# Earlier row statistics, an earlier root step and moved products in a fused token, attention and FFN kernel

### Which function is being tuned?

```python
def _layernorm(x, axis=-1, eps=1e-05):
    m = jnp.mean(x, axis=axis, keepdims=True)
    v = jnp.var(x, axis=axis, keepdims=True)
    return (x - m) / jnp.sqrt(v + eps)
...
        # tok: codebook 2048 x 256, hidden 1024, index x is 8 x 512
        quantized = jnp.take(codebook, index, axis=0)
        h = jax.nn.gelu(jnp.einsum('bmd,dh->bmh', quantized, W1) + b1)
        rec = jnp.einsum('bmh,ho->bmo', h, W2) + b2
...
        # attn: 16 heads of 64, 4 key/value heads, causal, with an ALiBi term
        att = jnp.einsum('bhqd,bhkd->bhqk', q, k) / np.float32(np.sqrt(D))
        att = att + jnp.exp(alibi_log_slopes)[None, :, None, None] * rel[None, None]
        att = jnp.where(mask[None, None], att, -jnp.inf)
        m = jnp.max(att, axis=-1, keepdims=True)
        e = jnp.exp(att - m)
        att = e / (1.0 + jnp.sum(e, axis=-1, keepdims=True))
        out = jnp.einsum('bhqk,bhkd->bhqd', att, v)
        return out @ Wo
...
        # ffn: 256 -> rank 64 -> 1024 -> rank 64 -> 256
        P = jnp.einsum('bsd,dr->bsr', x, U1)
        H = jax.nn.gelu(jnp.einsum('bsr,rf->bsf', P, V1) + b1)
        Q = jnp.einsum('bsf,fr->bsr', H, U2)
        return jnp.einsum('bsr,rd->bsd', Q, V2) + b2
...
    h = tok(x)
    h = h + attn(_layernorm(h))
    h = h + ffn(_layernorm(h))
```

### What does the change do?

The four `bn_stats` of the second norm leave `norm_front` and run one by one, each behind the VectorE addition of its projection tile `w`. What is left of `norm_front` (aggregation and the variance) runs at j = 6 instead of j = 7. The four small instructions after GpSimd's power become `norm_root` and run at j = 8; the scaling `norm_back` stays at j = 9. The halves of the next tokens, `x` at j = 7, go behind the first `exps` on ScalarE and behind the last `least_of` on VectorE. The second transpose of the norm, `y` 1, moves from behind the third unit of slot 10 to between the units of slot 11; `d` 0 moves from behind the third unit of slot 15 to between the units of that slot. The arithmetic and the number of instructions on tiles stay as they are.

```diff
@@ -568,10 +568,12 @@
     out = [] if s < EARLY else queries_and_keys(s)
     if i + 1 < B and j == 7:
         out.append(("x", i + 1, 0))
-    if i >= 1 and j == 8 + LAG:
-        out.append(("y", i - 1, 0))
+    if i >= 1 and j in (8 + LAG, 9 + LAG):
+        out.append(("y", i - 1, j - 8 - LAG))
     if 1 <= i < B and j == 1 + LAG:
         out.append(("w", i - 1, 0))
+    if i >= 1 and j == 13 + LAG:
+        out.append(("d", i - 1, 0))
     return out
 
 
@@ -583,8 +585,6 @@
         b = i - 1
         if b < B - 1 and 1 + LAG < j < 1 + LAG + NT:
             out.append(("w", b, j - 1 - LAG))
-        if j == 8 + LAG:
-            out.append(("y", b, 1))
         if j == 9 + LAG:
             out.append(("u", b, 0))
         if j == 10 + LAG:
@@ -593,7 +593,7 @@
                 out += [("g", b, m - 4), ("g", b, m - 3), ("f", b, m), ("f", b, m + 1)]
             out += [("g", b, m) for m in range(4, KF)]
         if j == 13 + LAG:
-            out += [("d", b, 0), ("d", b, 1)]
+            out.append(("d", b, 1))
     return out
 
 
@@ -888,12 +888,12 @@
 
                     act.activation(spare[:, :], ident[:, 0:1], ACT.Gelu_apprx_tanh)
                 for use in first(s):
-                    if use[0] != "k":
+                    if use[0] not in "kx":
                         high(*use)
                 if s < ALL:
                     exps(s, 0)
                 for use in first(s):
-                    if use[0] == "k":
+                    if use[0] in "kx":
                         high(*use)
                 for m in range(1, NT - 1):
                     if s < ALL:
@@ -954,11 +954,6 @@
                 dve.wait_ge(v_step, done[0])
 
             def norm_front(name):
-                src = h[:, name[1] % 3, :, :]
-                dve.wait_ge(h_added, NT * (name[1] + 1))
-                for t in range(NT):
-                    ins = dve.bn_stats(stats[:, t, :], src[:, t, :])
-                step(ins)
                 stepped()
                 for t in range(NT):
                     ins = dve.bn_aggr(mv[:, t, :], stats[:, t, :])
@@ -966,8 +961,7 @@
                 stepped()
                 dve.tensor_scalar(var[:, :], mv[:, :, 1], EPS, None, ALU.add).then_inc(var_done, 1)
 
-            def norm_back(name):
-                src = h[:, name[1] % 3, :, :]
+            def norm_root(name):
                 dve.wait_ge(guess_done, norm_no[name])
                 step(dve.tensor_tensor(tmp[:, :], guess[:, :], guess[:, :], ALU.mult))
                 stepped()
@@ -976,6 +970,9 @@
                 step(dve.tensor_scalar(tmp[:, :], tmp[:, :], -0.5, 1.5, ALU.mult, ALU.add))
                 stepped()
                 step(dve.tensor_tensor(guess[:, :], guess[:, :], tmp[:, :], ALU.mult))
+
+            def norm_back(name):
+                src = h[:, name[1] % 3, :, :]
                 stepped()
                 if name[1] >= 1:
                     dve.wait_ge(y_full, KD * name[1])
@@ -1026,6 +1023,8 @@
                 if kind == "w":
                     dve.wait_ge(w_full, NT * n + m + 1)
                     dve.tensor_tensor(h[:, n % 3, m, :], c_bank[:, 0:DIM], h[:, n % 3, m, :], ALU.add).then_inc(h_added, 1)
+                    dve.wait_ge(h_added, NT * n + m + 1)
+                    step(dve.bn_stats(stats[:, m, :], h[:, n % 3, m, :]))
                 if kind == "y":
                     dve.wait_ge(y_high, KD * n + m + 1)
                     dve.tensor_tensor(y_lo[:, m, :], y_bank[m], y_hi[:, m, :].bitcast(F32), ALU.subtract).then_inc(y_low, 1)
@@ -1068,20 +1067,17 @@
                     for use in queries_and_keys(s - 1):
                         low(*use)
                 for use in first(s):
-                    if use[0] not in "ky":
-                        low(*use)
-                for use in second(s - 1):
-                    if use[0] == "y":
+                    if use[0] in "qwy" and use != ("y", i - 1, 0):
                         low(*use)
                 if s < ALL:
                     least_of(s, 3)
                 for use in first(s):
-                    if use[0] == "k":
+                    if use[0] in "kxd":
                         low(*use)
                 if (s - LAG) % 2 == 0 and 2 + LAG <= s <= ALL + LAG:
                     o_rest((s - 2 - LAG) // 2)
                 for use in first(s):
-                    if use[0] == "y":
+                    if use == ("y", i - 1, 0):
                         low(*use)
                 for use in second(s - 1):
                     if use[0] == "g":
@@ -1089,8 +1085,10 @@
                 for use in second(s):
                     if use[0] not in "yg" and s >= EARLY:
                         low(*use)
-                if i >= 1 and j == 5 + LAG:
+                if 1 <= i < B and j == 4 + LAG:
                     norm_front(("y", i - 1))
+                if i >= 1 and j == 6 + LAG:
+                    norm_root(("y", i - 1))
                 if i >= 1 and j == 7 + LAG:
                     norm_back(("y", i - 1))
```

### What does the profiler show before the change?

One profiled execution on the slowest core, in us unless ns is written; L12 is line 12 of the kernel. 1 busy time (PEld: TensorE's weight loads), 2 busy tenths in 40 slices (PEclk: granted clock), 3 DMA queues, 4 the chain that ended last, 5 costly groups with the idle time before them and its releaser, 6 DMA issues.

```text
span 933.2 us, 16997 instructions
## 1 busy us (share of the span) xinstructions
PE 869.8 (93%) x5660; PEld 681.8 (73%) x5660; DVE 615.8 (66%) x1907; ACT 724.9 (78%) x1622; POOL 558.7 (60%) x471
## 2 busy tenths in 40 slices
PE   6999978999999998999999999999899999999997
PEld 5888956777866786578767876787667866787585
DVE  4565637777685769576848685767767685768434
ACT  6754338998689869896889788877988689869843
POOL 6000058789576867577657767585759576757530
PEclk9999999999999999999999999999999999999999
DMA  9333350001000200020000100010001000000000
GB/s 258 80 113 113 114 181 23 2 1 57 2 1 1 80 1 2 1 70 10 1 1 27 55 1 1 24 58 1 1 24 58 2 1 1 23 2 1 1 24 23
DMA packets 23605, 33.56 MB, mean 36 GB/s; under 512 B 2608, under 2 KB 20176, under 8 KB 23520
## 3 DMA queue, kind: packets, MB, share of 16 engines
q1 hardware_dynamic: 19760, 19.01, 6.4%
q0 software_dynamic: 3760, 13.48, 5.1%
HBM read 17.80 MB, written 14.68 MB: 35 GB/s over the span
## 4 chain that ended last, share of the span: by engine, by line
PE 53%; ACT 14%; DVE 11%; issue 6%; POOL 2%; DMA 0%; DVEq 0%; POOLq 0%; ACTq 0%
PE ps L1207 13%; PE ps L1404 13%; PE ps L1388 9%; PE ps L1375 6%; ACT probs L823 6%; DVE probs L995 5%; PE ps L1376 4%; ACT turned_sb L830 4%; PE ps L1355 4%; POOL probs L784 2%; ACT q_both L840 1%; ACT k_hi L845 1%; PE ps L1349 1%; DVE stats L960 1%; DVE q_both L1016 1%
## 5 line engine op out<-in xcount | busy, mean ns | idle before, releaser
L784 POOL TENSOR_SCALAR probs<-probs,sums 128x512 f32<-128x512 f32 (+2 forms) x384 | 476.2, 1254 | 207.5 <-DVE sums L1002 206.7
L995 DVE CUSTOM_DVE_ANT_0 probs<-ps,causal,slope 128x512 f32<-128x512 f32 (+3 forms) x512 | 267.2, 547 | 155.9 <-PE ps L1376 154.2
L823 ACT ACTIVATE probs<-probs 128x513 f32<-128x513 f32 (+3 forms) x512 | 283.7, 556 | 33.5 <-DVE probs L995 26.4
L830 ACT ACTIVATE turned_sb<-ps 128x1280 f32<-128x1280 f32 x128 | 157.2, 1228 | 56.0 <-PE ps L1388 55.3
L1375 PE MATMUL ps<-k_hi,q_both 128*128 128x512 f32 (+3 forms) x512 | 179.7, 351 | 12.0 <-DVE probs L995 10.2
L1404 PE MATMUL ps<-turned_sb,token_rows 128*64 128x512 f32 (+3 forms) x1024 | 152.0, 438 | 16.9 <-ACT turned_sb L830 16.9
L1388 PE MATMUL ps<-ident,probs 128*128 128x128 f32 x1280 | 161.6, 273 | 0.3
L1376 PE MATMUL ps<-k_lo,q_both 128*128 128x512 f32 (+3 forms) x512 | 152.8, 324 | 0.0
L1404 PEld LDWEIGHTS ps<-turned_sb,token_rows 128*64 128x64 f32 x1024 | 75.2, 136 | 102.0 <-issue 84.5
L1388 PEld LDWEIGHTS ps<-ident,probs 128*128 128x128 f32 x1280 | 143.0, 141 | 1.6 <-POOL probs L784 1.3
L1375 PEld LDWEIGHTS ps<-k_hi,q_both 128*128 128x128 f32 x512 | 96.5, 189 | 48.0 <-DVE probs L995 21.6
(11 more groups left out here) (226 smaller groups left out, 1464.8 us busy)
## 6 DMA issues: line engine op xcount, KB each, us to landing
out_dram<-token_rows SPq DMA_DIRECT2D x7, 512.0 KB, 2.9
token_table<-made SPq DMA_DIRECT2D x4, 768.0 KB, 4.0
rows<-in_L_tok_codebook_dram SPq DMA_DIRECT2D x4, 512.0 KB, 9.8
w_f<-in_L_tok_W_dram SPq DMA_DIRECT2D x8, 256.0 KB, 5.4
early_rows<-made SPq DMA_DIRECT2D x4, 512.0 KB, 3.0
early_values<-xn SPq DMA_DIRECT2D x4, 512.0 KB, 3.0
token_table<-xn SPq DMA_DIRECT2D x4, 512.0 KB, 4.8
wo_f<-in_L_attn_Wo_dram POOLq DMA_DIRECT2D x1, 1024.0 KB, 11.0
```

The source lines that it names most:

```text
L784: ins = pool.tensor_scalar(at, at, recip[:, s % P_RING, q:q + 1], None, ALU.mult)
L823: act.activation(at, at, ACT.Exp, bias=least, scale=-1.0, accum_out=sums[:, s % P_RING, q:q + 1]).then_inc(exped, 1)
L830: act.activation(turned_sb[:, s % 2, :], turn_ps, ACT.Copy).then_inc(moved, 1)
L995: dve.tensor_tensor_reduce(out=probs[:, s % P_RING, start:end], in0=bank(unit % 2)[:, UNIT_AT[q]:UNIT_AT[q] + P * (q + 1)], in1=causal[:, ...
```

### How fast was the old version?

| what | value |
|---|---|
| time, median of 3 runs | 934.6 us |
| profiled execution: its time, and the span of its trace | 935.0 us, 933.2 us |
| TensorE matmul busy (PE) | 869.8 us, 93% |
| VectorE busy (DVE) | 615.8 us, 66% |
| ScalarE busy (ACT) | 724.9 us, 78% |
| GpSimd busy (POOL) | 558.7 us, 60% |
| chain that ended last, by engine | PE 53%, ACT 14%, DVE 11%, issue 6% |
| granted TensorE clock | 0.996 of full |

### What was predicted before the run?

The prediction took TensorE, busy 93% of the span, to bound the kernel, with ScalarE almost as full. Its terms, 7 + 6 - 3.5, gave about 9.5 us less: 925 us, with a range of 919 to 931 us.

### Did it help?

The kernel now needs 1.4% less time.

The change takes 921.22 us, the median of 4 runs (920.52 to 921.5), against 934.58 us of the kernel before in the same runs. The ratio is 0.9856, with a 95% interval of 0.9839 to 0.9873, so 13.4 us less. The profiled execution has a span of 918.7 us (933.2 us before).

The account below looks back on a forecast made before the run.

Parts of the forecast that it names:

- The main cause, the norm: Slots 8 to 10: scaled rows ready about 1.2 us sooner, TensorE's wait shrinks; 1.0 us a sequence, 7 us in all.
- the limit that it gave: Behind transpose y 0: the product needs ScalarE's move, ending at 461.2, so about 1.3 of the 1.46 us come free.
- The gaps between the units: Slots 11 and 15: y 1 and d 0 fill TensorE's 0.44 and 0.43 us waits for minima; 6 us over 7 sequences.
- The loss for the late y 1: Slot 11: u waits behind three minima, ScalarE stands before the exponentials; 0.5 us a sequence, 3.5 us taken back.

### Why was the prediction right?

The forecast was faster, 925 us in a range of 919 to 931, and 921.22 us were measured. Direction and main cause were right. The main cause is the norm: TensorE waited 10.1 us for the scaled rows before and waits 2.7 us after. The sum was 9.5 us for 13.4 us measured, because a loss was taken off that did not come.

**The main cause, the norm: right.** The prediction said that TensorE waits for the scaled rows because the norm's statistics and root steps (four small instructions that refine the root of the variance) stand before them in VectorE's queue, and that 1.0 us a sequence, 7 us, would come free, up to the point where ScalarE's move (the copy of the turned weights to SBUF) holds the next product, the one with the values. In the trace the wait fell from 10.1 to 2.7 us. The kernel before with the norm's parts alone took 927.72 us against 933.77 us in the same runs, 6.1 us; the change without them took 928.08 us, 6.9 us more than the change, and the wait was 10.1 us again. So this is half of the 13.4 us. Both parts are needed: the change with only the root put back took 923.94 us, 2.7 us more, and with only the statistics put back 923.66 us, 2.4 us more. They stand in one queue of VectorE, and taking both back costs more than the two singly, 6.9 against 5.1 us.

The size came out as well, 1.0 us a sequence. With the norm's parts alone, slot 10 (a slot is the work of one head of a sequence), where TensorE waits for the rows, became 1.07 us shorter and slot 9 0.1 us longer: the root now stands ahead of a minimum there, as the prediction had said. But the limit that it gave was not the one that held, and that the figure fits so well is in part luck. It had ScalarE's move stop the gain at 1.3 us. In the change the move ends at 456.26 us in the traced sequence and the values that need it start at 456.66, straight behind the transpose, while TensorE still waits 0.39 us for the scaled rows. Nor did the root steps and scalings keep their durations: in the traced sequence the four steps took 0.75 us instead of 1.26, the four scalings 1.66 us instead of 1.38.

**The gaps between the units: right in sum, wrong in the split.** y 1 is the norm's second transpose, d 0 the first of the two last FFN products of a sequence; both now stand between TensorE's units of scores, where it waited for VectorE's minima. The prediction gave them the waits that they would fill, 0.44 and 0.43 us a sequence, 6 us. d 0 alone is worth more: with it alone put back the kernel took 925.96 us, 4.7 us more, 0.65 us in each sequence. y 1 is worth less: with it alone put back the kernel took 922.87 us, 1.7 us more, and 1.5 us by the slots. In slot 11 a wait still stands behind it, 0.23 us in six of the seven sequences and 0.43 us in the traced one, 1.8 us in all where it was 3.1. VectorE reaches the minimum that ends it later than before: 1.14 us behind the start of the slot instead of 0.86, in the sequence that precedes the traced one, since it is still at the rests of other operands. Together the two are worth 6.1 to 6.4 us. The 6 us of the prediction are thus luck: one term was a third too small and the other twice too large.

The step that mis-sized d 0 was to take the idle time for the gap. Idle counts from the modelled end of the matmul in front. Slot 15 of the traced sequence in the kernel before:

```profile
497.17 0.27 PE L1376 MATMUL ps<-k_lo,q_both 128*128 128x128 f32 x1
...
498.10 0.28 PE L1376 MATMUL ps<-k_lo,q_both 128*128 128x256 f32 x1
```

Between these two stands the matmul that waited. It starts at 497.87 us, 0.70 us behind the one in front; in the change, d 0 follows that one after 0.11 us (491.13 to 491.24 us). So the gap is 0.59 us and not 0.43. The matmul behind the wait also takes 0.23 us to the start of the next, where in the change, without a wait, it takes 0.12 us (492.00 to 492.12 us). Against these 0.11 us stand 0.05 us that d 0's first product takes longer than its others. That makes 0.65 us, which is what came back. The Trainium skill's page "Perfetto Trace Analysis" (Identifying the Most-Contended Engine) warns that matmul busy time misleads because matmuls are pipelined. The trace agrees in that a matmul with a bar of 0.27 us is followed after 0.11 us; idle time counted from the end of such a bar reads too short.

**The loss for the late y 1: wrong.** This is the step that failed. The prediction took off 0.5 us a sequence, 3.5 us, because u (the first FFN product, which reads of y the halves that ScalarE rounds and the rests that VectorE makes) would wait for the rests of y behind three minima, and ScalarE would stand idle before the exponentials until y 1 came. Neither cost anything.

The rest of y 1 stood behind these three minima of slot 11 in the kernel before as well, and its place in VectorE's order did not change. In the sequence that precedes the traced one, in the kernel before and then in the change:

```profile
371.64 0.68 DVE L1031 TENSOR_TENSOR y_lo<-ps,y_hi 128x512 fp32r<-128x512 f32 x1
```

```profile
367.34 0.68 DVE L1030 TENSOR_TENSOR y_lo<-ps,y_hi 128x512 fp32r<-128x512 f32 x1
```

It starts 0.87 and 0.89 us behind the start of the third unit of scores there, and the idle time before u is 0.83 us in all seven sequences together, where it was 0.69 us. ScalarE does wait for y 1, 0.18 us in six of the seven sequences, but it stood idle for 0.31 us in that slot before, waiting for minima; in the traced sequence its move ends at 462.23 us, behind the rows of y 1, which TensorE has ready at 462.02. The fear was not empty: in a kernel with the rest of y 0 put next to that of y 1 (and the root and some moves earlier), u waited 0.70 us, 4.9 us in all, and slot 11 became 0.31 us longer a sequence. Without this loss the prediction's sum is 13 us.

**x's halves** were in no term of the sum. With them alone put back (ahead of the exponentials and the last minima of slot 7) the kernel took 922.28 us, 1.1 us more, of which the slots show 0.5 us; the rest is not clear of scatter.

**What is left.** TensorE waits 18.8 us for ScalarE's moved weights, now its longest wait. ScalarE's order is part of it: with the move put ahead of the last exponentials of the slot before, for three slots of each sequence, the kernel took 916.35 us. But of the 0.5 us gained in each of these slots about two thirds, taken over all three, came back a slot later, as waits for minima and for GpSimd's scaling.

### What carries over to other kernels?

When several engines each run a fixed order, look for instructions that are not needed yet but stand before those that are; small ones can move into a stretch where their engine idles, and the gain is at most what the bounding engine waited (here 7.4 of 10.1 us went). A product moved into a wait of the bounding engine fills it, and on TensorE the distance between starts tells how long the wait is better than the idle time. Before taking a loss off for something that comes later, look at where its consumer stands in its own queue and what it waits for already: a queue that has not yet reached it loses nothing. And look at more than one repeat of a stretch, since the one shown can be the exception.

### What did the runs show of the hardware that was not expected?

VectorE's root steps, on 128x4 elements, do not always take the same time. In the change, with GpSimd idle from 450.36 to 451.77 us, they took 0.15, 0.16, 0.17 and 0.16 us. With the same steps placed while GpSimd scaled weights (446.14 to 449.82 us), the last two took 0.45 and 0.40 us; in the kernel before, under the same load, the middle two took 0.41 and 0.43 us. The scaling of 128x256 elements took 408 ns in the median before, where GpSimd had just finished, and 471 ns after, where it was at work for most of the time. The Trainium skill's page "GPSIMD Engine Reference" (Specifications) says that GpSimd shares its SBUF interfaces with VectorE and contends with some of VectorE's forms, those with two SBUF inputs among them. The traces fit this in part. In the traces of all 14 kernels, none of the 197 root steps that ran clear of GpSimd's work took over 0.17 us; of the 195 that overlapped with it, half took the short time and the others up to 0.45 us. So a step was slow only beside a busy GpSimd, but a busy GpSimd did not make every step slow: of the steps with two inputs many stayed at 0.16 us, and the slowest has one tensor input. What decides between them no run shows, so the cause is argued and not shown.
